# Destination logits summed in PSUM, and the guard ahead of the exp moved to ScalarE, in a fused two-layer GNN kernel

### What is the reference?

```python
h = (x @ W).reshape(N, H, C)                      # H = 4 heads, C = 64
a_src = jnp.einsum('nhc,hc->nh', h, att_src)
a_dst = jnp.einsum('nhc,hc->nh', h, att_dst)
e = a_src[src] + a_dst[dst]
e = jnp.where(e > 0, e, NEG_SLOPE * e)
e_max = jax.ops.segment_max(e, dst, num_segments=N)
alpha = jnp.exp(e - e_max[dst])
denom = jax.ops.segment_sum(alpha, dst, num_segments=N)
alpha = alpha / (denom[dst] + EPS)
agg = jax.ops.segment_sum(h[src] * alpha[:, :, None], dst, num_segments=N)
```

### What was edited?

TensorE issues three accumulating matmuls of eight columns per tile, one for each bf16 part, where it issued one of 24 columns; VectorE's sum over the parts goes, and its next operations read the logits out of PSUM. VectorE's `min` goes, and ScalarE takes Relu of the negated value and then the exp of the negated result. TensorE's matmuls of a group wait for the whole of VectorE's work on the group before, where they waited for the sum over parts.

```diff
-        ad = cut_a(4 * GROUP * H).rearrange("p (s k h) -> p s k h", s=2, k=GROUP)
+        a_dst = PS[:, 1, 0:GROUP * 2 * H].rearrange("p (k j) -> p k j", k=GROUP)
 ...
 # ScalarE
                 if there(g - 1):
-                    wait(act, s_z, 5 * g)
-                    a.activation(hg[:, m, :, D:HW], za[:, m % 2, :, :], ACT.Exp).then_inc(s_p, 1)
+                    wait(act, s_z, 3 * g)
+                    a.activation(za[:, m % 2, :, :], za[:, m % 2, :, :], ACT.Relu, scale=-1.0).then_inc(s_zr, 1)
+                    wait(act, s_zr, g)
+                    a.activation(hg[:, m, :, D:HW], za[:, m % 2, :, :], ACT.Exp, scale=-1.0).then_inc(s_p, 1)
 ...
 # TensorE
                     wait(pe, s_ots, g + 1)
-                    wait(pe, s_z, 5 * (g - 1) + 1)
+                    wait(pe, s_z, 3 * g)
                     for k in range(GROUP):
-                        last = mm(PS[:, 1, k * 6 * H:(k + 1) * 6 * H], ots[:, s, k, :],
-                                  ac3[:, ds(b[k], 1), :, :].rearrange("p o i j -> p (o i j)"), start=True, stop=True)
+                        for i in (2, 1, 0):
+                            last = mm(a_dst[:, k, :], ots[:, s, k, :],
+                                      ac3[:, ds(b[k], 1), i, :].rearrange("p o j -> p (o j)"), start=(i == 2),
+                                      stop=(i == 0))
                     last.then_inc(s_ad, 1)
 ...
 # VectorE
-                if there(g - 1):
-                    wait(dve, s_ad, g)
-                    v.tensor_reduce(ad[:, m % 2, :, :],
-                                    PS[:, 1, 0:GROUP * 6 * H].rearrange("p (k i j) -> p k j i", k=GROUP, i=3),
-                                    AX.X, ALU.add).then_inc(s_z, 1)
 ...
-                    wait(dve, s_z, 5 * g - 4)
-                    v.tensor_tensor(za[:, m % 2, :, :], hg[:, m, :, D:HW], ad[:, m % 2, :, 0:H], ALU.add).then_inc(s_z, 1)
+                    wait(dve, s_ad, g)
+                    v.tensor_tensor(za[:, m % 2, :, :], hg[:, m, :, D:HW], a_dst[:, :, 0:H], ALU.add).then_inc(s_z, 1)
 ...
-                    wait(dve, s_z, 5 * g - 2)
-                    v.tensor_tensor(za[:, m % 2, :, :], zb[:, m % 2, :, :], ad[:, m % 2, :, H:], ALU.subtract
+                    wait(dve, s_z, 3 * g - 1)
+                    v.tensor_tensor(za[:, m % 2, :, :], zb[:, m % 2, :, :], a_dst[:, :, H:], ALU.subtract
                                     ).then_inc(s_z, 1)
 ...
-                if there(g - 1):
-
-                    wait(dve, s_z, 5 * g - 1)
-                    v.tensor_scalar(za[:, m % 2, :, :], za[:, m % 2, :, :], 0.0, None, ALU.min).then_inc(s_z, 1)
```

More of the change, by code:

```diff
@@ L290, in bass_gat_equivariant_kernel @@
             "s", "hps hev sdin sdf sdst sdp sdT amax gmax lg self acc0 dl")
-        (s_idx, s_oh, s_otp, s_ots, s_ad, s_z, s_p, s_msg, s_agg, s_acc, s_f1, s_t1, s_h1, s_f2, s_t2, s_h2, s_f3,
-         s_wev) = sems("a", "idx oh otp ots ad z p msg agg acc f1 t1 h1 f2 t2 h2 f3 wev")
+        (s_idx, s_oh, s_otp, s_ots, s_ad, s_z, s_zr, s_p, s_msg, s_agg, s_acc, s_f1, s_t1, s_h1, s_f2, s_t2, s_h2, s_f3,
+         s_wev) = sems("a", "idx oh otp ots ad z zr p msg agg acc f1 t1 h1 f2 t2 h2 f3 wev")
         slots = "0 1 2 3"
@@ L1175, in step_a @@
                 if there(g - 1):
-                    wait(dve, s_z, 5 * g - 3)
+                    wait(dve, s_z, 3 * g - 2)
                     leaky(zb[:, m % 2, :, :], za[:, m % 2, :, :]).then_inc(s_z, 1)
```

### Where does the old version spend its time?

One profiled execution on the slowest core, in us unless ns is written; L12 is line 12 of the kernel. 1 busy time (PEld: TensorE's weight loads), 2 busy tenths in 40 slices (PEclk: granted clock), 3 DMA queues, 4 the chain that ended last, 5 costly groups with the idle time before them and its releaser, 6 DMA issues.

```text
span 6802.2 us, 215021 instructions
## 1 busy us (share of the span) xinstructions
PE 6355.5 (93%) x46102; PEld 4511.6 (66%) x46103; DVE 5151.9 (76%) x16784; ACT 3715.3 (55%) x11167; POOL 4831.6 (71%) x4057
## 2 busy tenths in 40 slices
PE   6899999999999988899999999999999999999976
PEld 5555555555555545577777777777777777777754
DVE  3888888888888889876676767667676767667679
ACT  2555555555555544455555555555555555555532
POOL 3777777777777755477777777777777777777778
PEclk8999999999999988799999999999999999999999
DMA  5888888888888864488888888888888888888898
GB/s 183 237 249 250 248 248 250 249 248 249 249 249 248 250 180 153 140 135 137 137 137 138 136 138 136 138 137 137 137 137 138 136 138 136 138 137 137 137 261 299
DMA packets 1213481, 1244.72 MB, mean 183 GB/s; under 512 B 216575, under 2 KB 1124736, under 8 KB 1213344
## 3 DMA queue, kind: packets, MB, share of 16 engines
q0 software_dynamic: 328176, 468.28, 45.2%
q1 hardware_dynamic: 885266, 776.00, 37.0%
HBM read 641.49 MB, written 602.17 MB: 183 GB/s over the span
## 4 chain that ended last, share of the span: by engine, by line
PE 54%; issue 5%; POOL 3%; DVE 1%; POOLq 0%; DMA 0%; SPq 0%; ACT 0%; DVEq 0%; ACTq 0%
PE PS L921 24%; PE PS L939 12%; PE PS L956 8%; PE PS L964 5%; PE PS L968 2%; POOL d_n L591 1%; POOL arena L554 1%; PE PS L931 1%; POOL arena L550 1%; POOL out L585 0%; PE PS L930 0%; PE PS L893 0%; DVE arena L1246 0%; POOL d_n L588 0%; DVE arena L1238 0%
## 5 line engine op out<-in xcount | busy, mean ns | idle before, releaser
L573 POOL DMA_INDIRECT part<-arena,c_idx x1664 | 2582.8, 1552 | 1058.3 <-issue 528.5
L534 POOL DMA_INDIRECT big<-h_tab,big x1664 | 1751.5, 1053 | 512.1 <-issue 266.1
L921 PEld LDWEIGHTS PS<-arena 128*128 128x128 f32 x13312 | 1550.1, 192 | 499.3 <-issue 496.9
L921 PE MATMUL PS<-arena 128*128 128x128 f32 x13312 | 1708.7, 282 | 1.9 <-DVE arena L1321 1.9
L718 ACT COPY arena<-PS 128x512 f32<-128x512 f32 x1664 | 978.2, 588 | 675.7 <-PE PS L921 675.7
L846 PE MATMUL PS<-big 128*128 128x260 f32 x3328 | 1040.6, 415 | 195.3 <-DVE big L1151 192.0
L1281 DVE TENSOR_TENSOR arena<-PS,srcF 128x512 f32<-128x512 f32 x416 | 287.7, 692 | 927.6 <-PE PS L968 927.6
L846 PEld LDWEIGHTS PS<-big 128*128 128x128 f32 x3328 | 530.1, 188 | 673.4 <-issue 418.4
L1151 DVE TENSOR_TENSOR big<-big,PS 128x260 f32 x1664 | 701.0, 421 | 334.6 <-PE PS L846 333.4
L939 PE MATMUL PS<-arena,w2m 128*64 128x128 f32 (+1 forms) x6656 | 902.2, 392 | 0.3 <-ACT arena L718 0.2
L730 ACT COPY arena<-PS 128x512 f32<-128x512 f32 x832 | 488.3, 587 | 619.6 <-PE PS L964 614.9
(11 more groups left out here) (179 smaller groups left out, 9800.5 us busy)
## 6 DMA issues: line engine op xcount, KB each, us to landing
w_tab<-big SPq DMA_DIRECT2D x416, 520.0 KB
arena<-w_tab SPq DMA_DIRECT2D x1664, 130.0 KB
part<-arena SPq DMA_DIRECT2D x1664, 32.1 KB
ot_tab<-big SPq DMA_DIRECT2D x416, 128.0 KB
arena<-ot_tab SPq DMA_DIRECT2D x416, 128.0 KB
arena<-part SPq DMA_DIRECT2D x392, 128.5 KB, 3.5
big<-h_tab,big POOLq DMA_INDIRECT x1664
part<-arena,c_idx POOLq DMA_INDIRECT x1664
```

The lines of the kernel that those rows point to most:

```text
L534: pool.indirect_dma_start(hg[:, s, k, :], None, h_tab, bass.IndirectOffsetOnAxis(ap=sidx[:, s, k:k + 1], axis=0)).then_inc(s_hg[s], 16)
L573: pool.indirect_dma_start(part[q], bass.IndirectOffsetOnAxis(ap=c_idx[:, s, k:k + 1], axis=0), o_cmb[:, s, k, :], None, compute_op=ALU.add ...
L921: last = mm(PS[:, T_BANK[k], j * P:(j + 1) * P], mid[:, m % 2, k, 2 * j:2 * j + 2, :].rearrange("p c u -> p (c u)"), same[:, m, k, :], sta ...
```

### What were the times without the change?

| what | value |
|---|---|
| median of 3 executions | 6797.4 us (6792.06 to 6802.32) |
| the profiled execution: own time / span | 6803.88 us / 6802.2 us |
| busy, whole span: PE / VectorE / ScalarE / GpSimd | 93% / 76% / 55% / 71% |
| busy between 1000 and 1500 us (attention): PE / VectorE / ScalarE / GpSimd | 458.05 / 426.15 / 289.94 / 387.76 us of 500 |
| groups of the attention stage in those 500 us | 92 (368 matmuls of line 870, four to a group) |

### What was expected?

TensorE was taken to pace the attention group; VectorE's savings bring nothing, and eight more matmul pairs a group add 83 to 100 us to about 6797 us, giving 6892 us, range 6840 to 6950.

### Did it help?

The kernel now needs 4.7% more time.

The changed kernel took 7114.65 us (median of 4; 7112.05 to 7117.45) against 6798.12 us before: ratio 1.0466, 95% interval 1.0448 to 1.0485. It is about 317 us slower. The profiled execution took 7117.45 us with a span of 7115.8 us.

A forecast was written before the change was run, and what follows sets the result against it.

The forecast's parts named there:

- TensorE paces the attention group, and VectorE's saved time turns into waiting: Attention stage: TensorE sets 5.43 us a group; VectorE's saved 0.25 and 0.17 us become longer waits, bringing TensorE nothing.
- GpSimd's gathers run almost without a pause: Attention stage, rival: gathers or VectorE's add_up chain set the pace; time stays about 6797 us; chance within 0.2%: 0.10.
- ScalarE's Relu fills idle time and the exp starts earlier: Attention group, ScalarE: Relu uses idle time; exp can start earlier, as VectorE's subtract ends about a microsecond before its min.
- Eight more pairs of weight load and matmul: TensorE's back-to-back stretch: eight more pairs cost 0.20 to 0.24 us a group, 83 to 100 us over 416 groups.
- More address work may add to it: TensorE's matmuls on the dynamic node block: more address work may add to the pairs' cost; no size given.

### Why the prediction had the right sign and the wrong size

The forecast was 6892 us (6840 to 6950); the measured time is 7115 us. The main cause of the loss is TensorE's sequencer, through which its instructions pass to the array: each matmul whose address is computed from a register comes with a register operation there, 0.13 us from one to the next, and the change makes twelve of them in a row where there were four. With all twelve at a fixed address the kernel took 6883.64 us, so 231 us of the loss go with the computed addresses and 82 us, against a kernel before of 6801.94 us run beside it, with the eight more pairs of weight load and matmul.

- **TensorE paces the attention group, and VectorE's saved time turns into waiting: right, with the size of the saving too large.** With one matmul a tile put back and the rest of the change kept (two of the three parts left out), the kernel took 6799.94 us against 6801.94 us, ratio 0.9997 (0.9987 to 1.0007). VectorE's wait for TensorE's sums rose from 74.1 to 98.2 us in 500 us, and TensorE's wait for VectorE stayed at 41.7 us, against 41.9 us. The rise is 0.26 us a group where the forecast had 0.42 us, the lengths of the two instructions; this size was not in the sum. The forecast's words that GpSimd's gathers run almost without a pause do not fit the trace of before: GpSimd idled 112.5 of 500 us ahead of them, and TensorE's sums ended 54.9 us of that.
- **ScalarE's Relu fills idle time and the exp starts earlier: right.** In the traces the exp starts 0.64 us behind the start of the group's fourth and last sum before (1205.89 against 1205.25) and 0.21 us ahead of it after (1200.67 against 1200.88), behind the Relu, and the run above shows no cost.
- **Eight more pairs of weight load and matmul cost 25 to 30 ns each, 83 to 100 us in all: this step failed.** The pace was read from pairs whose addresses were ready before the array came to them, and it holds only for those. With the twelve at a fixed address, 26 ns a pair, the kernel took 6883.64 us, 82 us above the one before: about the low end of the forecast cost, and inside the forecast range. With computed addresses the pairs took 67 ns each on the mean, and the step cost 0.69 us more a group instead of 0.20 to 0.24 us; over 416 groups 287 us. Nine of the twelve still came 25 ns apart, and the last three 0.12 us apart, as fast as their register operations. A further 0.21 us of idle every fourth group makes 21 us over the run, together about 308 of the 317 us. In the traces this idle stands where the loop's branch, 0.21 us on the sequencer once in four groups, starts too late to be hidden behind the array's work; in the kernel before the same branch cost no idle. No run tried the branch by itself.
- **"More address work may add to it": named, and put at nothing in the sum.** The price stood in the trace of before. One register operation a matmul was listed on the sequencer at line 870, about 0.13 us from start to start (1200.5 to 1200.9 for four). They began 0.7 us into the stretch from the fourth sum to the transposes, which took 1.78 us, so that twelve would have ended about 2.2 us into it.

The size does not grow evenly with the number of addresses. From the fourth sum to the transposes the stretch took 1.98 us with none of the twelve computed, 1.99 us with eight (6909.66 us in all) and 2.47 us with twelve. With eight the array's work hides them all but the late branch; from eight to twelve each adds (2.47 - 1.99) / 4 = 0.12 us on the mean, the sequencer's own step. Numbers between eight and twelve were not run. Moving six of the twelve ahead of another matmul of the same stretch changed nothing (7115.97 us), although it had been expected to give back 125 us or more: the stretch begins with a wait for VectorE, and behind that wait the sequencer's work is the same in either order (2.46 against 2.47 us).

Accumulation in PSUM plays no part that the runs show: the split into three alone, into separate columns and with VectorE's sum and min kept, took 7124.13 us, ratio 1.0469 (1.0452 to 1.0486).

Two rules of the Trainium skill bear on this. "TensorE: Matmul & The Clock Gate", section "Wait — 56ns, not 53.3ns?", puts the start-to-start of matmuls at no less than about 25 ns however few the columns; the trace agrees for the prepared ones (twelve in 0.31 us, 26 ns). "Advanced Engine Details and Errata", section "Sequencer Loop", has a control instruction executed in the sequencer's own microcode, while engine instructions are pushed into a queue; the trace agrees as far as it goes: register operations of 46 ns stand in the sequencer's own rows, and the matmuls prepared behind them drain at 25 ns.

### What carries over to other kernels?

Price a matmul by its array time and by its sequencer time, and expect the longer. Here twelve matmuls took TensorE 0.31 us at a fixed address and 0.81 us at computed ones. Where the address comes from a register, count the register operations between the last wait of that engine and the point where its array would run dry, and take their start-to-start from the trace; splitting one wide matmul into narrow ones at computed addresses multiplies exactly that. Taking work off an engine that waits for the pacing engine brought nothing here (6799.94 against 6801.94 us) while TensorE set the pace.

### What did the runs show of the hardware that was not expected?

A register operation of 46 ns on TensorE's sequencer comes with a step of 0.13 us from one computed matmul to the next, five times the 26 ns of a prepared pair. The busy shares do not show it: PE is 93% busy before and after, since the matmul records (166 ns each) overlap when the matmuls come 25 ns apart and still cover most of the gaps when they come 0.12 us apart. The loop's branch takes 0.21 us on TensorE's sequencer, 208 ns in the changed kernel and 215 ns before, against 45 ns on ScalarE's. It was hidden before, while the array had work for longer, and shows as 0.20 us of idle once a turn where the sequencer reaches it late.
